# Exponentials in four buffers, ScalarE's other work behind a pair's second exponential, banks by slot

## The edit

The exponentials `e` with their sums get four buffers where there were two, by `g % 4`; `act_exp` waits for probabilities four groups back. ScalarE quantises the projections of two slots together, after the exponential of an odd group, where it quantised one after each; the copies `oT` move there as well. VectorE takes the two maxima of a pair one after the other, ahead of a transposed half, and widens two projections beside an even group; residual additions stay beside the slot after their fill. A projection goes to bank 1 - j, a transpose to bank j. GpSimd's additions `x_bo` move from slots 0 and 1 of attention 1's phase to slot 7 of the phase before and slot 1, and the load of x behind them by one slot. The fills of the last but one phase are in other slots. To make room in memory, two rows that only the second stage needs are loaded there.

```diff
-        P_Y_FILLS = {1: [("k2", 0)], 2: [("k2", 1)], 3: both("o1"), 4: [("v2", 0)],
-                     5: both("h2T") + [("q2", 0)], 6: [("q2", 1)], 7: [("v2", 1)]}
+        P_Y_FILLS = {3: both("o1"), 4: both("k2"), 5: both("h2T", "q2"), 6: [("v2", 0)], 7: [("v2", 1)]}
...
+        E_BUFS = 4
...
-            return 1 - j if name == "q2" and stage == "last" else j
+            return j if name.split("@")[0] in ("hT", "h2T") else 1 - j
...
-            e = sb(one, "e", [P, 2, 4, TOK])
+            e = sb(one, "e", [P, E_BUFS, 4, TOK])
...
-                if not (isinstance(n, int) and n < 2):
-
-                    act.wait_ge(prob_scaled, 4 * (n - 1))
+                if not (isinstance(n, int) and n < E_BUFS):
+
+                    act.wait_ge(prob_scaled, 4 * (n - E_BUFS + 1))
                 for i in range(4):
-                    nc.scalar.activation(e[:, s, i, :], S[s][:, i // 2, i % 2, :], ACT.Exp, bias=bias[:, s, i:i + 1],
-                                         scale=qk_scale[:, ph.a:ph.a + 1],
-                                         accum_out=sums[:, s, i:i + 1]).then_inc(exp_done, 1)
+                    nc.scalar.activation(e[:, g % E_BUFS, i, :], S[g % 2][:, i // 2, i % 2, :], ACT.Exp,
+                                         bias=bias[:, g % 2, i:i + 1], scale=qk_scale[:, ph.a:ph.a + 1],
+                                         accum_out=sums[:, g % E_BUFS, i:i + 1]).then_inc(exp_done, 1)
...
-            def late(ph, prev, g, by=1):
-
-                p, s = (ph, g - by) if g >= by else (prev, g + GROUPS - by)
-                if p is None:
-                    return []
-                return [at(p.stage, p.b, n, j) for n, j in p.steps(s) if kind_of(n) not in ("hT", "h2T")]
+            def late(ph, prev, *slots):
+
+                found = []
+                for g in slots:
+                    p = ph if g >= 0 else prev
+                    if p is not None:
+                        found += [at(p.stage, p.b, n, j) for n, j in p.steps(g % GROUPS)]
+                return found
+
+            def early(ph):
+                return ph is P_B or ph is P_Y
+
+            def quantised_beside(ph, prev, g):
+
+                if early(ph) and g == 6:
+                    return late(ph, prev, 5)
+                if early(ph) and g == 7:
+                    return late(ph, prev, 6)
+                return late(ph, prev, g - 2, g - 1) if g % 2 else []
+
+            def widened_beside(ph, prev, g):
+                if early(ph) and g == 7:
+                    return late(ph, prev, 5)
+                if g == 0 and prev and early(prev):
+                    return late(ph, prev, -2)
+                return late(ph, prev, g - 3, g - 2) if g % 2 == 0 else []
...
-                    if prev and g in (0, 4):
-                        act_oT(act, prev, g // 4)
                     act_exp(act, ph, g)
-                    for where in late(ph, prev, g):
+                    for where in quantised_beside(ph, prev, g):
                         if kind_of(where[2]) in QUANTISED:
                             act_quantise(act, where)
                     for where in transposed(ph, g, 0):
                         act_transposed(act, where)
-                    if g == ph.ctx_at:
+                    if g == 1 and prev and prev.a == 0:
+                        act_oT(act, prev, 0)
+                    if g == 3 and prev:
+                        act_oT(act, prev, 1)
+                    if g == 7 and ph.a == 1:
+                        act_oT(act, ph, 0)
+                    if ph.ctx_at is not None and g == ph.ctx_at - 1:
                         act_ctx_high(act, ph, prev)
...
-                    fills = [f for f in late(ph, prev, g, 2) if kind_of(f[2]) in QUANTISED]
+                    fills = [f for f in widened_beside(ph, prev, g) if kind_of(f[2]) in QUANTISED]
...
                     if g % 2 and into:
-                        dve_max(dve, into, m)
+                        for i in range(2):
+                            dve_max(dve, into, m + i)
                     for where in transposed(ph, g, 1):
                         dve_transposed(dve, where)
-                    if g % 2 and into:
-                        dve_max(dve, into, m + 1)
                     if g == ph.ctx_at:
                         dve_ctx(dve, ph, prev)
-                    for where in late(ph, prev, g):
-                        if kind_of(where[2]) not in QUANTISED:
+                    for where in late(ph, prev, g - 1):
+                        if kind_of(where[2]) in ("o1", "o2"):
                             dve_residual(dve, where)
...
-                    if g in (0, 1) and ph.a == 0 and ph.stage in ("loop", "peeled"):
-
-                        if g == 0:
-                            pool.wait_ge(ln["xhat_done"], TT * (ln_x1(ph.b + 1) + 1))
-                        else:
-                            pool_beside_max(pool, ph, g)
-                        pool_x_bo(pool, ph.b + 2, g)
+                    if ph.stage in ("loop", "peeled") and (ph.a, g) in ((1, 7), (0, 1)):
+                        half = 1 - ph.a
+                        wait_emptied(pool, (ph.stage, ph.b, "o1", half))
+                        pool_beside_max(pool, ph, g)
+                        pool_x_bo(pool, ph.b + 2, half)
...
-                        turn_phase(one_, {0: [lambda: load_x(b3, b3)], 6: [lambda: store("loop", b)]})
+                        turn_phase(one_, {1: [lambda: load_x(b3, b3)], 6: [lambda: store("loop", b)]})
```

## What the kernel has to compute

```python
def _attn(x, ctx, wq, wk, wv, wo, bo, dq, dk, dv, dw):
    q, k, v = heads(x @ wq), heads(ctx @ wk), heads(ctx @ wv)
    sim = einsum('bhid,bhjd->bhij', _fq(q, dq, 128.0, 8), _fq(k, dk, 128.0, 8)) * SCALE
    attn = softmax(sim, axis=-1)
    out = einsum('bhij,bhjd->bhid', _fq(attn, dw, 0.0, 8), _fq(v, dv, 128.0, 8))
    return merge(out) @ wo + bo

h1 = _ln(x, ln1_g, ln1_b)
x = _attn(h1, h1, a1_wq, ...) + x
h2 = _ln(x, ln2_g, ln2_b)
x = _attn(h2, context, a2_wq, ...) + x
```

## The kernel as it stood

| what | value |
|---|---|
| time, median of three runs | 2836.47 us |
| time of the profiled execution | 2836.69 us |
| its span | 2834.9 us |
| TensorE busy | 2594.9 us, 92% |
| VectorE busy | 1652.6 us, 58% |
| ScalarE busy | 1427.6 us, 50% |
| GpSimd busy | 674.5 us, 24% |
| TensorE / VectorE / ScalarE busy from 568 to 852 us | 248.5 / 238.8 / 214.4 us of 284 us |

### Profiler output for the unedited kernel

One profiled execution on the slowest core, in us unless ns is written; L12 is line 12 of the kernel. 1 busy time (PEld: TensorE's weight loads), 2 busy tenths in 40 slices (PEclk: granted clock), 3 DMA queues, 4 the chain that ended last, 5 costly groups with the idle time before them and its releaser, 6 DMA issues.

```text
span 2834.9 us, 54052 instructions
## 1 busy us (share of the span) xinstructions
PE 2594.9 (92%) x18304; PEld 2174.3 (77%) x18304; DVE 1652.6 (58%) x3945; ACT 1427.6 (50%) x3749; POOL 674.5 (24%) x1147
## 2 busy tenths in 40 slices
PE   5788888888888886599999999999999999999997
PEld 4566666666666664499999999999988888888885
DVE  5788888888888886454444444445344444444433
ACT  5577777777777775321111111113455555555554
POOL 1122222222222221222222222222222212212211
PEclk9899999999999997699999999999999999999999
DMA  4444433434444343512121212124011111111111
GB/s 153 88 87 85 86 85 84 94 85 91 86 85 87 83 89 60 161 68 81 52 81 52 81 52 81 52 96 149 23 52 52 44 52 52 44 44 50 53 37 38
DMA packets 335273, 211.06 MB, mean 74 GB/s; under 512 B 275568, under 2 KB 291952, under 8 KB 335216
## 3 DMA queue, kind: packets, MB, share of 16 engines
q1 hardware_dynamic: 335216, 210.34, 27.6%
HBM read 92.84 MB, written 50.33 MB: 51 GB/s over the span
## 4 chain that ended last, share of the span: by engine, by line
PE 55%; DVE 2%; issue 1%; ACT 1%; DMA 0%; POOL 0%; DVEq 0%; SPq 0%; POOLq 0%
PE AG L158 34%; PE Y L158 12%; PE XT L1275 2%; PE O L1298 2%; PE XT L1285 2%; PE XT L133 1%; DVE parts L1619 1%; DVE xhat L125 1%; PE Y L133 1%; PE O L1308 0%; DVE turned L187 0%; ACT stage L1515 0%; DMA stage<-in_ff_w_dram 0%; DVE mid_parts L1676 0%; POOL base L1829 0%
## 5 line engine op out<-in xcount | busy, mean ns | idle before, releaser
L158 PE MATMUL AG<-h_parts,up 128*128 128x256 f32 x6144 | 780.0, 285 | 12.0 <-DVE down L1600 8.7
L158 PEld LDWEIGHTS AG<-h_parts,up 128*128 128x128 f32 x6144 | 764.0, 193 | 24.5 <-issue 9.5
L597 ACT ACTIVATE e<-S,bias,qk_scale 128x256 f32<-128x256 f32 x1024 | 564.4, 565 | 186.8 <-POOL bias L773 135.6
L1483 ACT ACTIVATE gate<-AG,cols_pack 128x256 f32<-128x256 f32 x256 | 121.4, 474 | 672.7 <-PE AG L158 672.2
L1844 POOL TENSOR_TENSOR mid_parts<-mid_act,mid_parts 128x256 fp32r<-128x256 f32 x256 | 199.7, 780 | 1078.7 <-DVE mid_parts L1676 1078.7
L158 PE MATMUL Y<-down,mid_parts 128*128 128x512 f32 x1536 | 403.9, 400 | 0.0
L1669 DVE SCALAR_TENSOR_TENSOR mid_act<-AG,cols_pack,gate 128x256 f32<-128x256 f32 x256 | 123.4, 482 | 424.6 <-ACT gate L1483 423.8
L676 DVE TENSOR_REDUCE negmax<-S 128x4 f32<-128x1024 f32 x256 | 304.0, 1220 | 112.0 <-PE S L501 112.0
L158 PEld LDWEIGHTS Y<-down,mid_parts 128*128 128x128 f32 x1536 | 272.2, 189 | 68.8 <-issue 22.6
L694 DVE TENSOR_SCALAR pq<-e,rsum 128x256 uint16<-128x256 f32 x1024 | 306.5, 363 | 6.9 <-DMA pT<-pq 1.8
L149 PE MATMUL PJ<-w_a_wo,oT 128*128 128x512 f32 x512 | 239.1, 612 | 3.6 <-ACT oT L606 2.7
(11 more groups left out here) (125 smaller groups left out, 3579.5 us busy)
## 6 DMA issues: line engine op xcount, KB each, us to landing
stage<-in_ff_w_dram SPq DMA_DIRECT2D x48, 256.0 KB, 4.8
x_in<-in_x_dram SPq DMA_DIRECT2D x16, 512.0 KB, 3.6
ctx_in<-in_ctxT_dram SPq DMA_DIRECT2D x16, 512.0 KB, 3.6
mid_dram<-x SPq DMA_DIRECT2D x16, 512.0 KB, 2.7
own<-mid_dram SPq DMA_DIRECT2D x16, 512.0 KB, 3.3
own<-in_ctx_dram SPq DMA_DIRECT2D x16, 512.0 KB, 3.5
h_dram<-h3T SPq DMA_DIRECT2D x16, 512.0 KB, 2.6
k_dram<-own SPq DMA_DIRECT2D x16, 512.0 KB, 2.6
```

Of the source, the lines that this page charges most:

```text
L158: last = nc.tensor.matmul(acc, lhs(l), rhs(r), start=(start and i == 0), stop=(stop and i == 2))
L597: nc.scalar.activation(e[:, s, i, :], S[s][:, i // 2, i % 2, :], ACT.Exp, bias=bias[:, s, i:i + 1], scale=qk_scale[:, ph.a:ph.a + 1], accu ...
L1483: nc.scalar.activation(gate[:, f % 2, :], AG[f % 2][:, TOK:2 * TOK], ACT.Gelu, bias=ff_b1[:, c:c + 1]).then_inc(gate_done, 1)
```

## On the chip

The edit saved 3.2% of the run time.

| | before | after |
|---|---|---|
| time, median (4 runs each, the three of the table before among them) | 2837.56 us | 2746.16 us |
| ratio | | 0.9679, 95% interval 0.9662 to 0.9695 |
| span of the profiled execution | 2834.9 us | 2744.3 us |
| start of the kernel to the first loop round | 129.0 us | 122.9 us |
| the 13 loop rounds | 864.7 us | 783.6 us |

The change saves 91.4 us, 3.2%. Of the 90.6 us that the two spans differ by, 81.1 us lie in the 13 rounds of the loop (eight pairs of groups each). The stretches are bounded by the starts of score matmuls.

A forecast was written before the change was run, and what follows sets the result against it. TensorE should become the limit of the first stage, at about 7.5 us a pair. Of 0.73 us a pair waiting before scores, 0.5 us goes: 64 us over 128 pairs, giving 2772 us, range 2742 to 2812.

The forecast's parts named there:

- the main mechanism: First stage: exponentials run back to back and quantisations fall where ScalarE waits for the next bias, leaving about 6.6 us.
- The loop without quantisation and wait: Scores, max, bias, exponentials, scores: 2.05 us to the first exponential plus two groups of 2.3 us, about 6.6 us.
- TensorE's own work: First stage, per pair: two projection halves of 3.04 us, scores, outputs, gaps and transposes, about 7.5 us, becoming the limit.
- Of 0.73 us a pair of waiting before scores, 0.5 us would go: TensorE's wait before scores in the first stage: 0.5 us a pair saved, 64 us over 128 pairs.
- The 0.23 us a pair that the forecast held back: Wait before scores expected to stay: VectorE, busy 8 tenths, keeps some pairs late, as both maxima come first.
- 8.25 us a pair: First stage before the change: 784 us over 95 pairs, of which 1.0 us a pair is TensorE waiting for ScalarE.
- The wait for a bank behind the transposes: TensorE's wait for a bank after transposes in the first stage: left as it is.
- The rest, the moved x additions among it: GpSimd's moved x additions and the late load of two rows: taken as nothing.
- Slower by banks emptied only once a pair: Banks emptied behind the second exponential: TensorE waits 0.3 us more a pair, 38 us more, 2875 us; chance of slower 0.06.

## Looking back

### Why the prediction was right on the whole, and one step of it was not

The forecast was 2772 us, 64 us less than before; measured were 2746.16 us against 2837.56 us, 91.4 us less. The direction and the main mechanism held; the sum was short by 27 us. The time lies near the fast end of the stated range (2742 to 2812 us), because two effects that the sum did not hold, the additions and the clock, fell the same way.

**The main cause.** The loop from scores through maxima, bias and a pair's exponentials to the next scores no longer outlasts TensorE's own work in seven pairs of eight. A round of eight pairs at full clock fell from 65.4 to 60.3 us while TensorE was busy for 57.3 us in both; its waits for an exponential before scores fell from 5.8 to 1.3 us a round. Over 13 rounds the shorter round gives some 66 us. No single part does it: four buffers alone in the kernel before gave 26.6 us, and with only two buffers the changed kernel lost 59 us of its gain, because VectorE makes the probabilities of an odd group only behind both maxima and the widenings, and ScalarE has to wait for them (6.8 us a round). Putting the quantisations back between a pair's groups cost 32 us.

**The loop without quantisation and wait would take about 6.6 us, and TensorE's own work about 7.5 us a pair, so that TensorE becomes the limit.** Right in its order, with the second size somewhat high: TensorE is busy for 57.3 / 8 = 7.16 us a pair, and the 60.3 / 8 = 7.54 us that a pair takes hold 0.37 us of idle time. In the pair with the least work, two projection halves, it goes from scores to scores in 6.61 us with no idle time on TensorE.

**Of 0.73 us a pair of waiting before scores, 0.5 us would go, 64 us over 128 pairs.** About right for what it counted. With the additions of GpSimd put back in the changed kernel a round at full clock took 61.2 us, 4.2 us less than before: 0.53 us a pair. Some 0.5 us of the 4.2 us lie in the pair from which the copy of the context went, a piece of the same kind that the forecast did not name. The 0.23 us a pair that the forecast held back, because VectorE would be late with both maxima first, are mostly there, for another reason: 1.3 us a round, 0.16 us a pair, all of it in one pair. There the maxima begin 1.33 us after the scores, as VectorE still makes probabilities, where another pair has 0.44 us; but in the kernel before it was 1.07 us in that pair, so most of this lateness is old. And the bias waits some 0.4 us for GpSimd's addition in its new place. For a buffer ScalarE's exponentials wait nowhere in a round of the changed kernel. The sizes of the forecast did not agree with each other: from 8.25 us a pair to TensorE's 7.5 us would have been 0.75 us a pair, 96 us over 128 pairs. Measured in the loop were 81.1 us over 104 pairs, 0.78 us a pair, with the additions and the clock in it.

**The wait for a bank behind the transposes would stay as it is.** Nearly: it fell from 2.2 to 1.5 us a round. TensorE's next fill now goes into the bank that ScalarE's copy empties, the earlier of the two, and no longer into VectorE's.

**The rest, the moved x additions among it, would count for nothing.** This is the step that failed. Moved alone in the kernel before, the two additions gave 19.9 us; put back in the changed kernel, they cost 18.1 us. In the kernel before GpSimd's addition began 0.14 us before VectorE's probabilities, and one of these then took up to 1396 ns where the median is 347 ns; with the additions moved none took more than 356 ns. The next exponentials waited for it; in the changed kernel with the additions put back they waited for the bias that GpSimd makes behind the addition. Either way the pair was 0.9 to 1.0 us longer, 12 to 13 us in all, and the rest of the 18 to 20 us went with the clock and the ends of the stage. The row that says so, four probabilities in 2.17 us, stood in the trace before; other calls of the same instructions took 1.14 us. The Trainium skill, "SBUF — State Buffer", section "Terms", says that VectorE and GpSimd take their shared port pair as an exclusive lock, so that the loser blocks fully instead of sharing it. By that rule a probability that begins behind the addition waits until the addition ends, and the trace agrees: one began 0.14 us after an addition of 1.38 us, took 1.39 us and ended 0.15 us behind it.

**The clock was not in the sum.** In 7 of 13 rounds of the kernel before, 24 matmuls that take 3.13 us at full clock took 5.40 us, at a granted clock of 0.52 of full speed, near the lower level of 1.2 GHz. Those seven rounds cost 14.5 us, and none of it is left: the changed kernel keeps full clock through the whole loop. The Trainium skill, "TensorE: Matmul & The Clock Gate", section "What's actually happening", says that the clock follows how busy TensorE has been and has only the two levels 1.2 and 2.4 GHz; a full and a nearly halved speed for the same matmuls agree with it. Ahead of the slow stretch TensorE waits for exponentials and, after outputs and transposes, for the bank. With that first wait at 2.66 us (kernel before) 7 rounds held half clock, at 2.27 us (additions put back) 4, at 2.0 us (four buffers) 8, at 1.66 to 1.84 us 2 to 4, and at 1.35 us (changed kernel) none. So a longer wait goes with more such rounds, but loosely: equal waits gave 2 and 4 rounds, and in the kernel before six rounds with the same 2.66 us stayed at full clock. What picks the rounds is open. With the changed kernel's order and only two buffers, three of four such rounds were no longer than the others, as TensorE's wait behind the slow stretch shrank from 0.98 us to 0.2 us or less.

**Slower by banks emptied only once a pair.** It did not come about. ScalarE waits for TensorE's projections (3.0 us a round), not TensorE for ScalarE's quantisations.

The sum by stretches: 66.6 us in the loop at full clock and 14.5 us of half clock there, 6.1 us ahead of the loop, 3.4 us behind it. Of the 66.6 us, 12 us are the additions, and the other 54.6 us stand against what the forecast counted: 0.5 us for each of the loop's 104 pairs, 52 us. Outside the loop it had 12 us for 24 pairs, where 9.5 us were measured. So the 27 us by which the sum was short are nearly all the additions and the half clock: the first it took as nothing, the second it did not have.

### What to carry to other kernels

When a bound engine waits for a loop through others, list everything that lies between the loop's links, and move each piece to the place where its engine waits anyway; then the buffers have to be deep enough for the new order, as with two instead of four the order gave a third of its gain. In such a sum, add what the idle time does to TensorE's clock, and compare one instruction's time between its calls: a probability that takes four times its median beside an addition of GpSimd is a cost on the path, even when GpSimd is busy a quarter of the time.

### What was not expected of the hardware

- A VectorE instruction on SBUF data (128x256, float32 to uint16) went from 347 ns to 1396 ns beside a GpSimd addition of 128x512 in 1.38 us; the maxima, which read PSUM, took the same 2.35 us for two in the changed kernel, where an addition of 1.29 us lies beside them.
- The granted clock fell in the middle of a stage in which TensorE was busy for 57.3 of the 65.4 us of a round at full clock, and no single wait in a round was above 2.7 us; 24 matmuls then took 5.40 instead of 3.13 us.
- Matmuls at half clock need not lengthen the time: with two buffers in the changed kernel, three rounds in which TensorE was busy for 58.8 instead of 57.6 us took the same 63.85 us, since a wait of 0.98 us behind them shrank.
